# One change to a two-layer routed feed-forward kernel: order of its first stage's tables, context turns and low parts, of the loads and turns at the passage to the second layer, and of its last products

## The chip, the cores and the metric

Trainium2, one core. The metric is the device time in us of one execution of the program; lower is better. The engines are TensorE (PE), VectorE (DVE), ScalarE (ACT), GpSimd (POOL) and SyncE (SP, which issues DMAs).

## The reference

Two residual layers on x (2048 rows of 512, fp32):

```
x = x + xattn(layernorm(x))       # token id picks one of 4 experts, weights = ctx[e] (512 x 512)
    # y = (silu(h ctx[e]^T) * (h ctx[e]^T)) ctx[e]^T ; out = y where expert == e
x = x + ffn(layernorm(x))
    # routed: top 2 of 8 experts (512 -> 2 x 352 -> 512), capacity 640 rows each, softmax weights
    # shared: silu(h Wg) * (h Wu), 1408 wide, then down to 512, for all rows
```

## The kernel before

Every fp32 product is made of three passes over a high and a low part: ACT copies a value to the high part, DVE subtracts it for the low part, and PE runs (low, high), (high, low), (high, high), each over 4 chunks of 128. There is no scheduler: each engine has its program written out by hand, with semaphores between them.

*First stage.* Rows are sorted by expert into 19 tiles of 128 (`GT` = 19). DVE counts members with PE (L1212 to L1213, scan L763), gets each token's slot, and writes two one-hot tables into `area_b`: `pick1` (L781) over lanes and `vals1` (L785 over columns, L787 times the token number). 16 matmuls (L1232) turn them into the table of tokens by position; three DVE operations (L806 to L808) give `get1`, which POOL's gathers (L444) use. `position_table` (L813 to L818) gives `put1` for the scatters (L452). Between these the context's four 512 x 512 matrices land in `acc`, PE transposes them in 8 turns of 8 transposes (`turn_ctx`, L1224) through three bank pairs, ACT copies the high parts and DVE makes the low parts (`lo_ctx`). `keep_warm` (L1263) runs matmuls whose output nobody reads.

Per tile k: gather, statistics (L822 to L824), root on POOL (L459, L461), norm (L834), turn of h1 (L1241), high and low part, z (`z_of`, 12 matmuls L1251), SiLU (L606), product with z (`times_u`, L847), turn of a1, y (`y_of`), x1 = x + y (L862), its statistics, norm (L856), and a scatter of x1 and h2 to `xh_rows` in DRAM, in token order. PE's loop step i does turn of a1(i), z(i+1), turn of h1(i+2), y(i). The first z's and y(0) stand ahead of the loop.

*Passage.* SP loads h2 back in four blocks of four tiles (`load_h2`, L359, spread so that DVE's 32 x 32 transposes suffice) once the tiles before are stored, and x1 (`load_x1`, L364) into `acc`, where it stays. DVE turns tile u of h2 (`turn_h2`, L868) in banks 6 and 7, ACT and DVE copy the parts. Block 3 lands in `rows`, which is free only after the last tile. The shared part is 11 x 4 blocks n: gate and up (L1315), SiLU (L647), product (L987), high and low part, down (L1346), four additions on DVE (L957). Blocks 0 to 3 are tiles 0-3, 4-7, 8-11, 12-15 of h2; PE waits ahead of block n for the high parts of its four tiles and ahead of its second pass for their low parts.

```
def turns_of(n):
    return (((), ()), ((), ()), ((12, 13), (14, 15)))[n] if isinstance(n, int) and n < 3 else ((), ())
```

gives the h2 tiles whose high parts ACT makes within block n, ahead of and behind its copy of the product.

*Rest.* Tables of the second routing are computed between blocks, then 8 experts run on gathered rows, with sums (L1156) and stores (L518) to the output. The program ends with the last expert's `down_part`s (L1441), split into chunks 0 and 1 (`early_down`) and 2 (`late_down`).

## Time and profile before

| | |
|---|---|
| median of 3 runs | 788.48 us (787.15 to 788.64) |
| profiled execution | 787.27 us, span 785.2 us |
| PE busy | 766.5 us (98%) |
| DVE busy | 512.5 us (65%) |
| ACT busy | 227.9 us (29%) |
| POOL busy | 254.4 us (32%) |
| mean granted clock | 0.995 |

Times in the views are us from the start of the span. "Busy" counts an engine from the start to the end of its instructions. A row of the timeline gives start, length, engine, line, operation, output and inputs, and in brackets the idle time before it and who ended it; x2 means that two neighbours of one kind are merged. The granted clock is the share of full speed at which PE was allowed to run.

### The profile page before, as it was taken

The page shows a single profiled execution, that of the slowest core. Times are in us where ns is not written, and L with a number is a line of the kernel's source. Part 1 is how long each engine was busy: PE and PEld are TensorE (multiplying, and loading weights), DVE is VectorE, ACT ScalarE, POOL GpSimd, SP SyncE. Part 2 cuts the span into 40 slices and gives each one's busy share as a digit, 9 for nine tenths or more (in the row PEclk, how much of TensorE's full clock was granted, in tenths as well). Part 3 has the DMA queues.
Part 4 walks back from the last instruction along what each step waited for, and adds up shares of the span by engine and source line. Part 5 has one row for each costly group of instructions (what it writes and reads, how often), then busy time and mean ns, then how long its engine had stood idle before and what let it go on. Part 6 is the DMA issues. An engine that isn't in the chain of part 4 may idle for free.

```text
span 785.2 us, 12764 instructions
## 1 busy us (share of the span) xinstructions
PE 766.5 (98%) x3884; PEld 654.4 (83%) x3885; DVE 512.5 (65%) x940; ACT 227.9 (29%) x422; POOL 254.4 (32%) x325
## 2 busy tenths in 40 slices
PE   6899999979999999999999999999999999999997
PEld 6688888767788888888888888889999999999996
DVE  7788899973365777755464554786666666757632
ACT  4222333422121321112212122333443433433411
POOL 2555543300053000044343000075354343453342
PEclk9999999999999999999999999999999999999999
DMA  8332652580101101088999201257665755756422
GB/s 291 114 127 95 175 148 94 154 233 23 40 4 46 40 1 42 4 228 236 266 252 252 67 1 39 72 212 248 206 180 170 219 168 160 217 157 206 128 73 74
DMA packets 99120, 107.19 MB, mean 137 GB/s; under 512 B 20398, under 2 KB 76718, under 8 KB 99088
## 3 DMA queue, kind: packets, MB, share of 16 engines
q0 software_dynamic: 18896, 57.72, 23.4%
q1 hardware_dynamic: 80192, 49.07, 22.2%
q8 instruction: 16, 0.26, 0.1%
q14 instruction: 16, 0.13, 0.1%
HBM read 75.16 MB, written 35.28 MB: 141 GB/s over the span
## 4 chain that ended last, share of the span: by engine, by line
PE 91%; DVE 5%; DMA 1%; issue 1%; POOL 1%; ACT 0%; SPq 0%; DVEq 0%; POOLq 0%; ACTq 0%
PE ps L1315 29%; PE ps L1428 21%; PE ps L1346 15%; PE ps L1251 11%; PE ps L1441 11%; PE ps L1241 2%; DVE area_b L742 1%; PE ps L1357 1%; DMA rows<-xh_rows 1%; DVE area_a L742 1%; DVE ps L868 1%; PE ps L1373 0%; POOL acc L444 0%; PE ps L1224 0%; PE ps L1263 0%
## 5 line engine op out<-in xcount | busy, mean ns | idle before, releaser
L1315 PE MATMUL ps<-area_b,area_a 128*128 128x512 f32 x1032 | 244.7, 393 | 4.0 <-ACT area_b L571 3.5
L1315 PEld LDWEIGHTS ps<-area_b,area_a 128*128 128x128 f32 x1032 | 195.2, 190 | 46.1 <-ACT area_b L571 4.0
L1428 PE MATMUL ps<-area_a 128*128 (+5 forms) x1152 | 173.7, 308 | 0.0
L1428 PEld LDWEIGHTS ps<-area_a 128*128 128x128 f32 (+1 forms) x1152 | 168.3, 180 | 5.6
L1346 PE MATMUL ps<-area_a 128*128 128x512 f32 x528 | 126.9, 389 | 0.0
L1346 PEld LDWEIGHTS ps<-area_a 128*128 128x128 f32 x528 | 99.0, 188 | 21.0 <-DVE area_a L742 0.4
L1251 PE MATMUL ps<-area_a,area_b 128*128 x456 | 114.7, 400 | 1.8 <-ACT area_b L571 1.0
L957 DVE TENSOR_TENSOR acc<-acc,ps 128x512 f32<-128x512 f32 x176 | 114.9, 682 | 0.0
L987 DVE TENSOR_TENSOR gated<-gated,ps 128x512 f32<-128x512 f32 x44 | 30.2, 687 | 120.2 <-PE ps L1315 120.2
L1251 PEld LDWEIGHTS ps<-area_a,area_b 128*128 128x128 f32 x456 | 82.8, 188 | 19.3 <-issue 2.7
L1441 PE MATMUL ps<-area_b 128*128 (+2 forms) x360 | 88.8, 395 | 0.0
L494 POOL DMA_INDIRECT rows<-xh_rows,pos x40 | 42.4, 1059 | 135.3 <-DVE ve L1098 85.8
L518 POOL DMA_INDIRECT out_x<-acc,put x40 | 41.2, 1029 | 120.6 <-DVE acc L1156 86.2
L1441 PEld LDWEIGHTS ps<-area_b 128*128 128x128 f32 (+1 forms) x360 | 66.9, 189 | 13.0
L647 ACT ACTIVATE gated<-ps 128x512 f32<-128x512 f32 x44 | 26.3, 598 | 146.7 <-PE ps L1315 146.7
L742 DVE TENSOR_TENSOR area_a<-raw_u,area_a 128x512 fp32r<-128x512 f32 (+1 forms) x68 | 42.9, 659 | 26.0 <-ACT area_a L571 25.2
L571 ACT ACTIVATE area_a<-gated 128x512 fp32r<-128x512 f32 x44 | 27.9, 633 | 100.0 <-DVE gated L987 99.0
L1146 DVE TENSOR_TENSOR gated<-gated,ps 128x256 f32<-128x256 f32 (+3 forms) x48 | 23.1, 482 | 50.7 <-PE ps L1428 50.7
L511 POOL DMA_INDIRECT acc<-out_x,get x40 | 42.4, 1061 | 27.1 <-DMA out_x<-acc,put 14.7
L571 ACT ACTIVATE area_b<-gated 128x256 fp32r<-128x256 f32 (+3 forms) x48 | 22.6, 471 | 93.6 <-DVE gated L1146 93.6
L571 ACT ACTIVATE area_b<-ps 128x512 fp32r<-128x512 f32 x54 | 31.3, 596 | 56.6 <-PE ps L1241 49.1
L571 ACT ACTIVATE area_a<-raw_u 128x512 fp32r (+3 forms) x68 | 38.4, 599 | 19.0 <-PE ps L1315 17.4
(160 smaller groups left out, 665.7 us busy)
## 6 DMA issues: line engine op xcount, KB each, us to landing
g_rows<-rows SPq DMA_DIRECT2D x160, 64.0 KB, 3.0
rows<-g_rows POOLq DMA_DIRECT2D x40, 256.0 KB, 5.3
raw_u<-in_L_ffn_w_up_gate SPq DMA_DIRECT2D x32, 256.0 KB, 3.7
raw_u<-n_L_ffn_shared_w_up_gate SPq DMA_DIRECT2D x22, 256.0 KB, 3.6
acc<-in_ctx SPq DMA_DIRECT2D x4, 1024.0 KB, 8.8
acc<-xh_rows SPq DMA_DIRECT2D x4, 1024.0 KB, 10.1
raw_d<-in_L_ffn_w_down SPq DMA_DIRECT2D x16, 256.0 KB, 4.6
acc<-xh_rows SPq DMA_DIRECT2D x12, 256.0 KB, 4.5
```

The source lines that it names most:

```text
L494: pool.indirect_dma_start(g_in[:, t], None, half_rows, bass.IndirectOffsetOnAxis(ap=pos2[:, w:w + 1], axis=0), bounds_check=2 * T - 1, oob ...
L511: pool.indirect_dma_start(out_new[:, t], None, of, bass.IndirectOffsetOnAxis(ap=get2[:, w:w + 1], axis=0), bounds_check=T - 1, oob_is_err= ...
L518: pool.indirect_dma_start(of, bass.IndirectOffsetOnAxis(ap=put2[:, w:w + 1], axis=0), out_new[:, t], None, bounds_check=T - 1, oob_is_err= ...
L571: act.activation(dst, src, ACT.Copy).then_inc(signal, 1)
L742: dve.tensor_tensor(dst, src, hi.bitcast(F32), ALU.subtract).then_inc(signal, 1)
L957: dve.tensor_tensor(y, y, ps[:, 2 + t, :], ALU.add).then_inc(s_add, 1)
L987: dve.tensor_tensor(gated[:, b % 2], gated[:, b % 2], ps[:, 1, :], ALU.mult).then_inc(s_mul, 1)
L1251: mm = pe.matmul(ps[:, bank, :], lhs[:, a, k, :], area_a[:, bass.ds(e * (2 * KD * D) + (b * KD + k) * D, D)], start=(n == 0), stop=(n == 3 ...
L1315: mm = pe.matmul(ps[:, g, :], weights[:, g, w, k, :], h2_t[:, b, m, k, :], start=(i == 0), stop=(i == 3 * KD - 1))
L1346: mm = pe.matmul(ps[:, 2 + t, :], a2_t[:, b % 2, a, t * P:(t + 1) * P], sh_d[:, w, :], start=(i == 0), stop=(i == 2))
L1428: mm = pe.matmul(ps[0:m, g, 0:n], up_w[:, c, g, w, k, 0:m], g_t[:, e % 2, a, k, t0 * P:t1 * P], start=(i == 0), stop=(i == 3 * KD - 1))
L1441: mm = pe.matmul(ps[:, 2 + t % 4, :], a3_t[0:CH[c], c, a, t * P:(t + 1) * P], dn_w[0:CH[c], e % 2, c, w, :], start=(a == LO and c == 0), s ...
```

## The change

At the start: the column one-hots come first and the lane one-hots in two halves; their product with the token (now token - 2048, so that one addition gives the table) and both small tables move from DVE to POOL, which reads a copy (`found_s`) of what PE found; the context's turns use eight listed bank pairs, one of them split, and the eighth turn stands behind `keep_warm`; PE runs z(1) ahead of the turn of a1(0) into bank 6, and turns h1(2) behind y(0); POOL's gathers and roots are interleaved differently. At the passage: x1's blocks 2 and 1 are loaded ahead of h2's block 3, and x1's block 3 waits for turn 13; turn 9 moves behind the norm of tile 17 and the low part of a1(18), and ACT's copy 8 behind a1(18); ACT makes the copies of tiles 12 and 13 in block 1, of 14 and 15 ahead of its copy in block 2; DVE makes the low parts of 14 and 15 right behind the product. At the end: `late_down(3)` stands ahead of `early_down(4)`.

```diff
@@ -53,7 +53,7 @@
 def turns_of(n):
-    return (((), ()), ((), ()), ((12, 13), (14, 15)))[n] if isinstance(n, int) and n < 3 else ((), ())
+    return (((), ()), ((), (12, 13)), ((14, 15), ()))[n] if isinstance(n, int) and n < 3 else ((), ())
@@ -81,7 +81,10 @@
     ROUTING = 5
     FIRST_UP = 8
     TURNS = 10
-    CTX_BANK = [0, 2, 6]
+    CTX_BANK = [0, 4, 6, 0, 4, 6, 1, 4]
+    SPLIT_CTX = 6
+    Z1_BANK = 6
+    CTX_FREE = [0, 0, 0, 1, 2, 3, 4, 5]
@@ -370,11 +390,12 @@
             load_h2(2)
             hold(s_tt, 2 * BT)
             load_x1(0)
-            hold(s_x1, GT)
-            load_h2(3)
-            load_x1(1)
             hold(s_tt, 3 * BT)
             load_x1(2)
+            hold(s_x1, GT)
+            load_x1(1)
+            load_h2(3)
+            hold(s_tt, 3 * BT + 1)
             load_x1(3)
@@ -466,17 +487,57 @@
             def root2(k):
                 root(s_st2, mv2, ve2, s_ve2, rstd2, s_rs2, k)
...
+                pool.wait_ge(s_found, 1)
+                link(pool.tensor_scalar(pos_f[:, :], pos_f[:, :], -float(T), 1.0, ALU.add, ALU.mult))
+                link(pool.tensor_tensor(pos_f[:, :], pos_f[:, :], found_s[:, :], ALU.mult))
+                pool.tensor_scalar(put1[:, :], pos_f[:, :], float(T), 1.0, ALU.add, ALU.mult).then_inc(s_tab1, 1)
+            pool.wait_ge(s_val1, 1)
+            pool.tensor_tensor(vals1[:, :, 0, :], vals1[:, :, 1, :].bitcast(F32),
+                               tok_less_t[:, :].unsqueeze(2).to_broadcast([P, NT, G]), ALU.mult).then_inc(s_val1, 1)
+            tile_experts()
             pool.wait_ge(s_tab1, 1)
             gather(0)
             gather(1)
             root1(0)
             gather(2)
+            root1(1)
             gather(3)
-            root1(1)
-            for k in range(4, 8):
-                gather(k)
+            position_table()
+            gather(4)
             root1(2)
+            gather(5)
+            gather(6)
             root1(3)
+            gather(7)
             pool.wait_ge(s_tab1, 2)
@@ -602,17 +677,21 @@
...
-            for i in range(-2, GT - 1):
+                    act_hi_h1(i + 2)
+            act_step(-2)
+            hi_ctx(EC * 2 - 1)
+            act_step(-1)
+            act_silu(1, 1, Z1_BANK)
+            act_hi_a1(0)
+            act_hi_h1(2)
+            for i in range(1, GT - 1):
                 act_step(i)
             hi_h2(7)
+            act_step(GT - 1)
             hi_h2(8)
-            act_step(GT - 1)
             hi_h2(9)
             hi_h2(10)
@@ -778,45 +857,27 @@
...
-            dve.tensor_tensor(pick1[:, :, :], lane[:, :].unsqueeze(1).to_broadcast([P, NT, P]),
-                              lane_i[:, :].unsqueeze(2).to_broadcast([P, NT, P]), ALU.is_equal).then_inc(s_pick1, 1)
             G = GT + 1
             dve.wait_ge(s_col, 1)
-            link(dve.tensor_tensor(vals1[:, :, 1, :], lane[:, 0:G].unsqueeze(1).to_broadcast([P, NT, G]),
-                                   col_i[:, :].unsqueeze(2).to_broadcast([P, NT, G]), ALU.is_equal))
-            dve.tensor_tensor(vals1[:, :, 0, :], vals1[:, :, 1, :].bitcast(F32),
-                              tok_pj[:, :].unsqueeze(2).to_broadcast([P, NT, G]), ALU.mult).then_inc(s_pick1, 1)
...
+            dve.tensor_tensor(vals1[:, :, 1, :], lane[:, 0:G].unsqueeze(1).to_broadcast([P, NT, G]),
+                              col_i[:, :].unsqueeze(2).to_broadcast([P, NT, G]), ALU.is_equal).then_inc(s_val1, 1)
+            half = [P, NT // 2, P]
+            for j in (0, NT // 2):
+                dve.tensor_tensor(pick1[:, j:j + NT // 2, :], lane[:, :].unsqueeze(1).to_broadcast(half),
+                                  lane_i[:, j:j + NT // 2].unsqueeze(2).to_broadcast(half),
+                                  ALU.is_equal).then_inc(s_pick1, 1)
...
-            for n in range(2):
-                lo_ctx(n)
...
+            lo_ctx(0)
             dve.wait_ge(s_perm1, 1)
-            found = ps[:, 5, 0:2 * G].rearrange("p (w c) -> p w c", w=2)
-            link(dve.tensor_scalar(put1_f[:, :], found[:, 1], -float(T), float(T), ALU.mult, ALU.add))
-            link(dve.tensor_tensor(put1_f[:, :], put1_f[:, :], found[:, 0], ALU.add))
-            dve.tensor_scalar(get1[:, :], put1_f[:, :], float(T - 1), None, ALU.min).then_inc(s_tab1, 1)
...
+            found = ps[:, 3, 256:256 + 2 * G].rearrange("p (w c) -> p w c", w=2)
+            dve.tensor_scalar(get1[:, :], found[:, 0], float(T), float(T - 1), ALU.add, ALU.min).then_inc(s_tab1, 1)
+            link(dve.tensor_scalar(put1_f[:, :], found[:, 0], float(T), None, ALU.add))
+            dve.tensor_copy(found_s[:, :], found[:, 1]).then_inc(s_found, 1)
@@ -903,18 +964,27 @@
                     x1_of(i)
                 dve_rest(i)
-            for n in range(2, EC * 2 - 2):
+            for n in range(1, 4):
                 lo_ctx(n)
+            stats_x(0)
+            lo_ctx(4)
+            norm_x(0)
+            stats_x(1)
+            lo_h1(0)
+            lo_ctx(5)
+            norm_x(1)
+            lo_ctx(6)
+            lo_ctx(7)
+            lo_h1(1)
+            times_u(0)
+            stats_x(2)
+            lo_a1(0)
+            norm_x(2)
+            times_u(1, 1, Z1_BANK)
+            stats_x(3)
+            lo_h1(2)
             dve.wait_ge(s_pad, 1)
-            dve_step(-4)
-            lo_ctx(EC * 2 - 2)
-            norm_x(0)
-            lo_ctx(EC * 2 - 1)
-            lo_h1(0)
-            stats_x(1)
-            for i in range(-2, GT - 2):
-                if i == 0:
-                    position_table()
+            for i in range(GT - 2):
                 dve_step(i)
@@ -967,14 +1037,14 @@
                 if isinstance(n, int) and n == 0:
                     lo_h2(10)
                     lo_h2(11)
+                if isinstance(n, int) and n == 2:
+                    lo_h2(14)
+                    lo_h2(15)
...
             def h2_late(n):
                 if isinstance(n, int) and n == 1:
                     turn_h2(12)
                     turn_h2(13)
-                if isinstance(n, int) and n == 2:
-                    lo_h2(14)
-                    lo_h2(15)
@@ -1105,9 +1175,9 @@
             x1_of(GT - 2)
             stats_x1(GT - 2)
             lo_h2(7)
-            turn_h2(9)
             norm_x1(GT - 2)
             lo_a1(GT - 1)
+            turn_h2(9)
             lo_h2(8)
             turn_h2(10)
             lo_h2(9)
@@ -1209,30 +1279,34 @@
...
-                if n >= 3:
-                    pe.wait_ge(s_ctl, n - 2)
+                after(pe, s_ctl, CTX_FREE[n])
+                if n == SPLIT_CTX:
+                    pe.wait_ge(s_found, 1)
...
-            for n in range(3):
+            for n in range(2):
                 turn_ctx(n)
-            pe.wait_ge(s_pick1, 2)
+            pe.wait_ge(s_val1, 2)
             for j in range(NT):
-                mm = pe.matmul(ps[:, 5, 0:2 * (GT + 1)], pick1[:, j, :], vals1[:, j].rearrange("p w c -> p (w c)"),
+                if j % (NT // 2) == 0:
+                    pe.wait_ge(s_pick1, 1 + j // (NT // 2))
+                mm = pe.matmul(ps[:, 3, 256:256 + 2 * (GT + 1)], pick1[:, j, :], vals1[:, j].rearrange("p w c -> p (w c)"),
                                start=(j == 0), stop=(j == NT - 1))
             mm.then_inc(s_perm1, 1)
-            for n in range(3, EC * 2):
+            for n in range(2, EC * 2 - 1):
@@ -1284,7 +1358,7 @@
                     expert = tile_expert(i)
                     turn_a1(i)
                 if isinstance(i, int) and i == -1:
-                    pe.wait_ge(s_ctl, EC * 2)
+                    pe.wait_ge(s_ctl, next_expert * 2 + 3)
@@ -1294,11 +1368,19 @@
...
-            keep_warm(4, 12)
-            pe.wait_ge(s_ctl, EC * 2 - 1)
+            keep_warm(2, 3)
+            turn_ctx(EC * 2 - 1)
+            pe.wait_ge(s_tile, 1)
             pe_step(-2)
-            for i in range(-1, 1):
-                pe_step(i)
+            pe_step(-1)
+            next_expert, expert = tile_expert(1), tile_expert(0)
+            pe.wait_ge(s_ctl, EC * 2 + 1)
+            z_of(1, next_expert, Z1_BANK)
+            turn_a1(0)
+            y_of(0, expert)
+            pe.wait_ge(s_h1, 3)
+            pe.wait_ge(s_lo1, 2)
+            turn(0, h1).then_inc(s_t1, 1)
             with pe.Fori(1, GT - 2) as i:
                 pe_step(i)
@@ -1478,8 +1560,8 @@
             early_down(2)
             early_down(3)
             late_down(2)
+            late_down(3)
             early_down(4)
-            late_down(3)
             late_down(4)
```

The moves on which the prediction rests, as DVE's program has them; the lines of the two kernels differ (742 is 821 now, 868 is 929, 822 is 883, 834 is 895, 856 is 917, 957 is 1027, 987 is 1057). `ps` is PSUM.

DVE in the last tiles, from tile 17's statistics on, before (`area_b` at 128x4x128 is a low part of h2, at 128x512 of a1):

```order
L822 BN_STATS part2<-rows 128x6 [waits h2_ready,x1_ready]
L824 BN_AGGR mv2<-part2 128x2 [waits part2_ready]
L742 TENSOR_TENSOR area_b<-ps,area_b 128x4x128 [waits h2_hi]
L868 STREAM_TRANSPOSE ps<-acc 128x512 [waits h2_lo,h2_block_landed2]
L856 TENSOR_SCALAR rows<-rows,mv2,rstd2 128x4x4x32 [waits rstd2_ready]
L742 TENSOR_TENSOR area_b<-ps,area_b 128x512 [waits a1_hi]
L742 TENSOR_TENSOR area_b<-ps,area_b 128x4x128 [waits h2_hi]
L868 STREAM_TRANSPOSE ps<-acc 128x512 [waits h2_lo,h2_block_landed2]
```

and now:

```order
L883 BN_STATS part2<-rows 128x6 [waits h2_ready,x1_ready]
L885 BN_AGGR mv2<-part2 128x2 [waits part2_ready]
L821 TENSOR_TENSOR area_b<-ps,area_b 128x4x128 [waits h2_hi]
L917 TENSOR_SCALAR rows<-rows,mv2,rstd2 128x4x4x32 [waits rstd2_ready]
L821 TENSOR_TENSOR area_b<-ps,area_b 128x512 [waits a1_hi]
L929 STREAM_TRANSPOSE ps<-acc 128x512 [waits h2_lo,h2_block_landed2]
L821 TENSOR_TENSOR area_b<-ps,area_b 128x4x128 [waits h2_hi]
L929 STREAM_TRANSPOSE ps<-acc 128x512 [waits h2_lo,h2_block_landed2]
```

Turn 9 (STREAM_TRANSPOSE) stood ahead of the norm, which waits for the root, and now stands behind the norm and a1's low part.

DVE in block 2 of the shared part, from turn 15 (`rows` holds h2's block 3) on, before:

```order
L868 STREAM_TRANSPOSE ps<-rows 128x512 [waits h2_lo,h2_block_landed3]
L987 TENSOR_TENSOR gated<-gated,ps 128x512 [waits up_ready,silu2_ready]
L957 TENSOR_TENSOR acc<-acc,ps 128x512 [waits down_ready,x1_block_landed1]
L957 TENSOR_TENSOR acc<-acc,ps 128x512 [waits down_ready]
L742 TENSOR_TENSOR area_a<-gated,area_a 128x512 [waits a2_hi]
L957 TENSOR_TENSOR acc<-acc,ps 128x512 [waits down_ready] x2
L742 TENSOR_TENSOR area_b<-ps,area_b 128x4x128 [waits h2_hi] x2
```

and now:

```order
L929 STREAM_TRANSPOSE ps<-rows 128x512 [waits h2_lo,h2_block_landed3]
L1057 TENSOR_TENSOR gated<-gated,ps 128x512 [waits up_ready,silu2_ready]
L821 TENSOR_TENSOR area_b<-ps,area_b 128x4x128 [waits h2_hi] x2
L1027 TENSOR_TENSOR acc<-acc,ps 128x512 [waits down_ready,x1_block_landed1]
L1027 TENSOR_TENSOR acc<-acc,ps 128x512 [waits down_ready]
L821 TENSOR_TENSOR area_a<-gated,area_a 128x512 [waits a2_hi]
L1027 TENSOR_TENSOR acc<-acc,ps 128x512 [waits down_ready] x2
```

The two low parts of h2 tiles 14 and 15 stood behind all of the block's additions and now stand right behind its product.

DVE at the start, from the gather's table on (`area_a` is a low part of the context), before:

```order
L808 TENSOR_SCALAR get1<-put1_f 128x20 [waits dve_table_step]
L742 TENSOR_TENSOR area_a<-ps,area_a 128x1024 [waits ctx_hi] x4
L822 BN_STATS part1<-acc 128x6 [waits x_rows_landed0,row_pads_cleared]
L824 BN_AGGR mv1<-part1 128x2 [waits part1_ready]
L742 TENSOR_TENSOR area_a<-ps,area_a 128x1024 [waits ctx_hi]
L834 TENSOR_SCALAR rows<-acc,mv1,rstd1 128x512 [waits rstd1_ready]
L742 TENSOR_TENSOR area_a<-ps,area_a 128x1024 [waits ctx_hi]
L742 TENSOR_TENSOR area_b<-ps,area_b 128x512 [waits h1_hi]
L822 BN_STATS part1<-acc 128x6 [waits h1_ready,x_rows_landed1]
L824 BN_AGGR mv1<-part1 128x2 [waits part1_ready]
L834 TENSOR_SCALAR rows<-acc,mv1,rstd1 128x512 [waits h1_transposed,rstd1_ready]
```

and now:

```order
L880 COPY found_s<-ps 128x20 [waits dve_table_step]
L821 TENSOR_TENSOR area_a<-ps,area_a 128x1024 [waits ctx_hi] x3
L883 BN_STATS part1<-acc 128x6 [waits x_rows_landed0]
L885 BN_AGGR mv1<-part1 128x2 [waits part1_ready]
L821 TENSOR_TENSOR area_a<-ps,area_a 128x1024 [waits ctx_hi]
L895 TENSOR_SCALAR rows<-acc,mv1,rstd1 128x512 [waits rstd1_ready]
L883 BN_STATS part1<-acc 128x6 [waits h1_ready,x_rows_landed1]
L885 BN_AGGR mv1<-part1 128x2 [waits part1_ready]
L821 TENSOR_TENSOR area_b<-ps,area_b 128x512 [waits h1_hi]
L821 TENSOR_TENSOR area_a<-ps,area_a 128x1024 [waits ctx_hi]
L895 TENSOR_SCALAR rows<-acc,mv1,rstd1 128x512 [waits h1_transposed,rstd1_ready]
L821 TENSOR_TENSOR area_a<-ps,area_a 128x512 [waits ctx_hi]
```

Ahead of h1's first norm stood seven low parts of the context, and now five; ahead of its second stood all eight, now six, and two more pieces stand between that norm and the low part of h1(1).

## Rows read from the trace of the kernel before

**Rows 1.** Busy time by stretches, whole core; the granted clock is third from the end.
```profile
4.30:6.60 2.30, 0.00 (x0) 0.00 (x0) 1.99 (x11) 0.00 (x0) 0.00 (x0) 1.00 1.01 368
...
174.00:176.00 2.00, 1.53 (x5) 0.68 (x3) 1.93 (x4) 0.00 (x0) 0.00 (x0) 0.50 0.28 61
...
250.00:500.00 250.00, 250.00 (x1122) 207.66 (x1121) 150.50 (x269) 53.60 (x87) 45.14 (x45) 1.00 0.40 112
```

**Rows 2.** Timeline of the passage, PE: start us, us, engine, line, operation, releaser.
```profile
173.44 2.07 PE L1315 MATMUL ps<-area_b,area_a 128*128 128x512 f32 x4 [3.55 <-ACT area_b L571]
...
175.98 6.85 PE L1315 MATMUL ps<-area_b,area_a 128*128 128x512 f32 x20 [0.47 <-DVE area_b L742]
...
182.67 2.66 PE L1346 MATMUL ps<-area_a 128*128 128x512 f32 x11
```

**Rows 3.** Timeline of the passage, DVE and ACT.
```profile
166.85 1.32 DVE L868 STREAM_TRANSPOSE ps<-rows 128x512 f32<-128x512 f32 x2 [3.96 <-DMA rows<-xh_rows]
...
171.09 0.67 DVE L987 TENSOR_TENSOR gated<-gated,ps 128x512 f32<-128x512 f32 x1
...
172.32 1.07 ACT L571 ACTIVATE area_b<-ps 128x512 fp32r<-128x512 f32 x2
...
174.66 1.27 DVE L742 TENSOR_TENSOR area_b<-ps,area_b 128x512 fp32r<-128x512 f32 x2
```

**Rows 4.** Passage: timeline (two rows), then the chain of waits (two rows).
```profile
146.81 0.73 DVE L868 STREAM_TRANSPOSE ps<-acc 128x512 f32<-128x512 f32 x1
146.81 0.57 POOL L461 TENSOR_TENSOR rstd<-ve,expo 128x1 f32<-128x1 f32 x1
...
156.16 2.12 DMA xh_rows<-rows,put
...
159.82 7.01 DMA rows<-xh_rows
```

**Rows 5.** Time to landing: block 3's last two loads; stores of tiles 16 and 15.
```profile
DMA to landing us min/median/max: 5.0/6.0/7.0
...
DMA to landing us min/median/max: 3.7/3.7/3.7
...
DMA to landing us min/median/max: 6.2/6.2/6.2
```

**Rows 6.** Timeline of the start, all engines.
```profile
6.86 2.29 DVE L781 TENSOR_TENSOR area_b<-lane,lane_i 128x2048 fp32r<-128x2048 f32 x1
...
10.09 1.94 ACT L571 ACTIVATE area_a<-ps 128x1024 fp32r<-128x1024 f32 x2 [0.37 <-PE ps L1224]
...
10.69 1.94 PE L1232 MATMUL ps<-area_b 128*128 128x40 f32 x16
...
13.49 0.18 DVE L808 TENSOR_SCALAR get<-put_f 128x20 int32<-128x20 f32 x1
...
13.57 4.68 DVE L742 TENSOR_TENSOR area_a<-ps,area_a 128x1024 fp32r<-128x1024 f32 x4
...
14.60 1.21 POOL L444 DMA_INDIRECT acc<-in_x,get  x1 [11.76 <-PE ps L1224]
...
22.54 3.06 PE L1251 MATMUL ps<-area_a,area_b 128*128 x12 [0.96 <-ACT area_b L571]
...
35.05 3.04 PE L1251 MATMUL ps<-area_a,area_b 128*128 x12
```

**Rows 7.** Timeline of the passage, the same POOL operation twice.
```profile
146.55 0.19 POOL L459 TENSOR_SCALAR ve<-mv 128x1 f32<-128x1 f32 x1
...
153.54 0.53 POOL L459 TENSOR_SCALAR ve<-mv 128x1 f32<-128x1 f32 x1 [3.69 <-DVE mv L824]
```

**Rows 8.** Timeline of the end, DVE's last sums and POOL's last stores.
```profile
779.81 1.44 DVE L1156 SCALAR_TENSOR_TENSOR acc<-ps,slot_w,acc 128x512 f32<-128x512 f32 x2 [1.31 <-PE ps L1441]
...
781.36 0.97 POOL L518 DMA_INDIRECT out_x<-acc,put  x1 [1.09 <-DVE acc L1156]
...
782.63 0.97 POOL L518 DMA_INDIRECT out_x<-acc,put  x1 [0.30 <-issue]
```

100 lines of the change are left out of this document (64 added, 36 removed).

## The prediction

> **What bounds the kernel now.** I read the busy time by stretches first, then who TensorE (PE) waited for, then the timeline at the three places that the change touches. From 250 to 500 us PE is busy for all of 250 us, 1122 matmuls at 0.223 us each [rows 1]; the profile table says 98% of the whole span. So a microsecond counts only where PE stands still or runs slowly, and what is gained there is kept to the end. There are three such places. At the start PE waits for tables, context and the first tiles until the second z starts in the loop's rhythm. At the passage to the shared blocks it waits 3.55 us for the turned rows of block 3 and 0.47 us for their low parts [rows 2], and this is dearer than it looks: the granted clock is 0.50 from 174 to 176 us [rows 1], the lower of its two levels, 1.2 GHz, so that 4 matmuls take 2.07 us and 20 take 6.85 us [rows 2], where 24 at 0.223 us would take 5.4 us. From 4.3 to 6.6 us PE also did nothing and the clock stayed at 1.00 [rows 1]; after the 3.55 us it fell. At the end, the last store waits behind DVE's last two weighted sums.
>
> **The passage: what is late next.** The chain is: the store of the last tile (2.12 us in flight), the four loads of block 3, the last issued at 159.82 us and 7.01 us in flight [rows 4], two turns at 166.85 us, two more with low parts between them, the product of block 2 at 171.09 us, ACT's high copies of tiles 14 and 15 from 172.32 us, which wait for ACT's own copy behind that product, and DVE's low parts of these tiles from 174.66 us, which wait behind four additions and a low part [rows 3].
>
> (a) Turn 9 moves behind the norm of tile 17 and the low part of a1. The norm can't start earlier, as its root ends at 146.81 + 0.57 = 147.38 us on POOL, and turn 9, from 146.81 us, filled just that wait [rows 4]. So y(18) gains nothing (0.05 us at most), and DVE has the turn's 0.65 us (two take 1.32 us [rows 3]) to do afterwards, in a stretch where it has no other gap. x1 of tile 18 and all behind it come 0.65 us later: **-0.65 us on the chain**, not on PE.
>
> (b) The loads of x1 change places: those of blocks 2 and 1 go out at some 152 us, ahead of block 3's instead of behind. Block 3's no longer share the engines with them, but the last tile's store now does. The last of four block 3 loads took 7.0 us, the fastest of the last pair 5.0 us [rows 5]; with nothing behind it I take 5.25 us, with 5.0 and 7.0 as bounds. The store took 2.12 us alone [rows 4]; one beside the load of x1's block 0 took 3.7 us and one beside a load of spread rows 6.2 us [rows 5]. x1 loads are what it meets now, so I take 3.7 us, bounds 2.1 and 6.2. Store at 156.16 + 0.65 us, stored at 160.5 us; from stored to the fourth issue it was 159.82 - (156.16 + 2.12) = 1.54 us [rows 4], so 162.05 us; landed at **167.3 us**, against 166.83 us. The new order of loads by itself pays for itself nearly, and no more.
>
> (c) The turns. From the landing L to the product it was 4.25 us, and that stays. Now ACT's high copies 14 and 15 stand ahead of its copy of a2, so the second ends one copy (0.6 us) behind turn 15, at L + 5.05 us; the low parts come straight behind the product (0.67 us), 1.27 us for both, done at L + 6.2 us [rows 3]. Before it was L + 6.6 and L + 9.1 us. PE is free from 173.44 - 3.55 = 169.89 us. With L = 167.3 us it starts its 4 matmuls at 172.4 us, an idle time of 2.5 us against 3.55 us, and the 20 at 173.5 us, and the next group at 173.5 + 20 x 0.223 = 178.0 us if the clock stays up, as it did over 2.3 us. Before, that group started at 182.67 us [rows 2]. **Gain 4.7 us**. The high copies of 12 and 13 now stand ahead of a SiLU on ACT; it ends at L + 2.6 us and is needed by the product at L + 4.25 us: nothing. x1's block 3 now waits for turn 13, some 168 us, and is first added four blocks on, behind more than 10 us of PE's work: nothing.
>
> **The start.** (d) One context turn fewer stands ahead of the permutation: it can begin where ACT's second copy does, 10.09 us, and takes 1.94 us [rows 6]: 12.03 us. DVE then needs one operation for the gather's table instead of three: done at 12.27 us, against 13.49 + 0.18 = 13.67 us, so the first gather goes at 13.2 us instead of 14.60 us. From there to the first z it was 22.54 - 14.60 = 7.94 us [rows 6], which gives 21.1 us, and 0.4 us more as the last context turn now stands ahead of the turn of h1: 21.5 us, 1.0 us earlier. (e) But the low parts of the context, 4.68 / 4 = 1.17 us each [rows 6], were done before the first z; now three of them (5 to 7) are still to come, with the low part and the norm of h1 tiles 0 and 1 between them. From 21.3 us DVE has 3.6 us of context and some 1.25 us of h1 to do, 26.1 us, and the second z waits for all of it: 26.2 us. (f) Then the second z stands ahead of the turn of a1, and y(0) waits for SiLU and high copy on ACT behind it, 26.2 + 3.0 + 1.35 = 30.55 us; and the turn of h1(2), now behind y(0), has its high copy uncovered: 2.85 us of y(0), 0.6 us of turn, 0.6 of copy, some lag, z(2) at 34.9 us. The trace has it at 35.05 us [rows 6]. **Gain 0.15 us**, bounds -1.2 and +1.2 us: three new waits of about 1 us each eat the earlier gather. POOL's tables (some 15 operations of 20 columns, each 0.2 us and more by the 0.19 us of one column [rows 7]) lie in its waits for statistics; if that cover went, gather 4 would be later, which is first read in the loop: nothing. The product of one-hots and tokens on POOL starts at 7.4 us and PE is not free until 10.09 us: hidden whether it takes 0.19 us (the one-column row) or 2.29 us (DVE's for 2048 columns [rows 6]); I take 0.8 us.
>
> One row speaks against this move. A POOL operation of 0.19 us took 0.53 us at 153.54 us [rows 7], while DVE ran an operation with both inputs in SBUF. The Trainium skill (SBUF — State Buffer, Who interferes with whom) says that a DVE instruction with two SBUF inputs and a GpSimd one that reads SBUF exclude each other for a whole instruction; by that rule the trace agrees, and POOL's product would wait for one or both halves of the one-hots, two such inputs each. That is the second rival below.
>
> **The end.** (g) Chunk 2 of tile 3 now comes straight behind that of tile 2. DVE's last two sums took 1.44 us from 779.81 us, POOL started the first of their stores at 781.36 us, 0.8 us behind its sum, and the second, 0.30 us behind the first, at 782.63 us [rows 8]. With the first sum done earlier the last store waits for its own sum alone: 781.25 + 0.8 = 782.05 us. **Gain 0.55 us.**
>
> Sum: 4.7 + 0.15 + 0.55 = 5.4 us off the profiled execution (787.27 us around a span of 785.2 us), 781.9 us. The median of the three runs is 1.2 us above it, so I forecast 788.48 - 5.4 = **783.1 us**.
>
> **Rivals.**
> 1. Block 3 lands early: the store isn't slowed (2.1 us) and the last load takes 5.0 us. L = 165.45 us, PE starts at 170.55 and 171.65 us, done at 176.1 us, gain 6.55 us instead of 4.7: **781.2 us**. For it: the x1 loads may be over before the store moves its rows. Against: two loads of 1 MB begin only at 152 us.
> 2. POOL's product is held by DVE until both halves of the one-hots are done (7.4 + 2.3 = 9.7 us) and the permutation starts at 10.6 instead of 10.09 us; the gather and all behind it follow: **783.6 us**. For it: the row of 0.53 us. Against: a single row, and POOL may come in between the halves.
> 3. The idle time stays above that of the trace's fall of the clock: L = 168.6 us (last load 6.5 us), PE starts at 173.7 us, and from there it is 9.0 us at the lower clock as before (182.67 - 173.44 = 9.23 less 0.2): 182.7 us, no gain at the passage: **787.8 us**.
> 4. Slower: the last tile's store, in the midst of 2 MB of x1, takes the 6.2 us that one beside another load did, and the last load its 7.0 us. L = 171.55 us, PE starts at 176.65 us, done at 185.65 us, 3.0 us later than now, less 0.7 us of (d) to (g): **790.8 us**. It decides from a landing at 169.3 us on, where gain and loss meet. Against: x1's 3.7 us row.
> That the change doesn't do what it says is no rival: in the order of instructions all moves are there.
>
> **How the numbers follow.** Forecast 0.54, early landing 0.14, POOL held 0.10, clock falls 0.14, slower 0.08. A measurement of this kernel can tell some 0.2%, 1.6 us. Faster by more than that: the first three, less a little of the first where the start loses its 1.2 us, 0.77; within it: 0.14; slower: 0.09. The range goes from 780.3 us, the early landing with 0.9 us more at the start, up to 787.6 us, just short of the case with the fallen clock; it leaves out that case's upper half and the slower one.
>
> **What would show it.** In the profile of the changed kernel: the last block 3 load lands about 0.5 us later than before relative to y(18), x1 of tile 18 about 0.65 us later; PE's idle time ahead of the last first-pass block is 2 to 3 us with the clock at 1.00; the group of down matmuls behind it starts about 4.7 us earlier; the second z waits for DVE's low part of the context; and z(2) starts within 1 us of 35 us. I am wrong if the clock still falls at the passage, if the loop's rhythm starts 2 us earlier or later, or if PE has a new idle time of over 1 us behind 185 us.

## The result and the profile after

The changed kernel takes 786.52 us (median of 11 runs, 783.56 to 789.75) against 789.18 us for the kernel before on the same chip (11 runs, 787.15 to 792.95), a ratio of 0.9969 with a 95% interval of 0.9956 to 0.9982: **faster by 0.3%, some 2.5 us**, where the forecast had 5.4 us off and 783.1 us. The profiled execution took 784.63 us around a span of 782.9 us, against 785.2 us. In its trace the 2.3 us of the span lie so: 1.0 us lost at the start (the first group of up matmuls, gate and up of block 0, begins at 151.65 instead of 150.63 us), 2.8 us gained at the passage (it is 1.74 us ahead behind it) and 0.56 us at the end.

**The passage.** Timeline of the changed kernel, PE (start us, us, engine, line, operation, idle time and releaser in brackets):

```profile
151.65 2.88 PE L1397 MATMUL ps<-area_b 128*128 128x512 f32 x12
...
157.65 2.97 PE L1397 MATMUL ps<-area_b,area_a 128*128 128x512 f32 x12 [0.26 <-DVE gated L1057]
...
160.46 2.88 PE L1428 MATMUL ps<-area_a 128*128 128x512 f32 x12
...
173.85 7.25 PE L1397 MATMUL ps<-area_b,area_a 128*128 128x512 f32 x24 [2.35 <-ACT area_b L632]
...
180.93 2.88 PE L1428 MATMUL ps<-area_a 128*128 128x512 f32 x12
```

In the trace of before, the same first up and first down groups:

```profile
150.63 2.88 PE L1315 MATMUL ps<-area_b 128*128 128x512 f32 x12
...
158.85 2.88 PE L1346 MATMUL ps<-area_a 128*128 128x512 f32 x12
```

The chain of waits of the changed kernel in the same stretch, the store of the last tile and the last load of block 3:

```profile
157.76 3.36 DMA xh_rows<-rows,put
...
162.67 6.15 DMA rows<-xh_rows
```

And the busy time by stretches (from:to, length, then busy us and count of PE, PEld, DVE, ACT, POOL, and the granted clock, DMA share and GB/s):

```profile
173.00:174.00 1.00, 0.15 (x1) 0.15 (x1) 1.00 (x3) 0.80 (x2) 0.00 (x0) 0.82 1.06 392
...
174.00:176.00 2.00, 2.00 (x5) 1.62 (x6) 2.00 (x4) 0.40 (x1) 0.00 (x0) 0.50 0.77 60
...
176.00:178.00 2.00, 2.00 (x8) 1.53 (x8) 1.92 (x4) 0.00 (x0) 0.00 (x0) 0.74 1.08 301
```

The standstill for block 3's rows is 2.35 us, where [rows 2] had 3.55 us and the forecast 2.5 us. The store took 3.36 us (forecast 3.7) and the last load 6.15 us (forecast 5.25). But the clock did not stay up: it is at 0.50 from 174 to 176 us and comes back only in the stretch behind. The 24 matmuls take 7.25 us; at the upper level 24 of them take 5.60 us in the same trace. The next group starts at 180.93 instead of 182.67 us [rows 2]. And there is a wait that was not there before: 0.26 us ahead of the row at 157.65 us; from first up to first down it is 8.81 us now, 8.22 us before.

**The start.** Timeline of the changed kernel, with the time to landing of the first gather behind its row:

```profile
6.72 3.45 PE L1296 MATMUL ps<-ident,acc 128*128 128x128 f32 x16 [2.31 <-DMA acc<-in_ctx]
...
7.42 2.89 DVE L866 TENSOR_TENSOR area_b<-lane,lane_i 128x1024 fp32r<-128x1024 f32 x2
...
7.58 1.63 POOL L524 TENSOR_TENSOR area_b<-area_b,tok_less_t 128x320 fp32r<-128x320 f32 x1 [4.76 <-DVE area_b L862]
...
11.90 0.18 DVE L878 TENSOR_SCALAR get<-ps 128x20 int32<-128x20 f32 x1 [0.46 <-PE ps L1306]
...
13.05 1.29 POOL L465 DMA_INDIRECT acc<-in_x,get  x1 [1.03 <-PE ps L1296]
...
DMA to landing us min/median/max: 5.2/5.2/5.2
...
18.31 0.69 DVE L883 BATCH_NORM_STATS2 part<-acc 128x6 f32<-128x512 f32 x1 [2.06 <-DMA acc<-in_x,get]
...
20.38 1.09 PE L1296 MATMUL ps<-ident,acc 128*128 128x128 f32 x8 [2.27 <-DVE area_a L821]
...
22.88 3.02 PE L1325 MATMUL ps<-area_a,area_b 128*128 x12 [0.96 <-ACT area_b L632]
...
27.41 2.99 PE L1325 MATMUL ps<-area_a,area_b 128*128 x12 [1.08 <-DVE area_a L821]
...
31.68 2.99 PE L1325 MATMUL ps<-area_a,area_b 128*128 x12 [0.84 <-ACT area_b L632]
...
35.89 3.00 PE L1325 MATMUL ps<-area_a,area_b 128*128 x12 [0.35 <-ACT area_b L632]
```

The gather went out at 13.05 us, as forecast (13.2), but its rows took 5.2 us to land, where those of before took 3.6 us, so DVE's first statistics start at 18.31 us, where they started before. The first z then is 0.34 us later than in [rows 6] and not 1.0 us earlier, the second at 27.41 (forecast 26.2), y(0) at 31.68 (30.55) and the third z at 35.89 us (34.9). Each is 1.0 to 1.4 us behind its forecast: in the main one term carried through a chain whose later steps have about the lengths that the forecast gave them.

**The end.** Timeline of the changed kernel, DVE's last sums and POOL's stores:

```profile
775.98 1.44 DVE L1226 SCALAR_TENSOR_TENSOR acc<-ps,slot_w,acc 128x512 f32<-128x512 f32 x2 [1.68 <-PE ps L1523]
...
777.53 0.97 POOL L579 DMA_INDIRECT out_x<-acc,put  x1 [6.61 <-DVE acc L1226]
...
778.76 0.75 DVE L1226 SCALAR_TENSOR_TENSOR acc<-ps,slot_w,acc 128x512 f32<-128x512 f32 x1 [1.33 <-PE ps L1523]
...
778.81 0.97 POOL L579 DMA_INDIRECT out_x<-acc,put  x1 [0.30 <-issue]
...
780.30 0.97 POOL L579 DMA_INDIRECT out_x<-acc,put  x1 [0.52 <-issue]
```

The second and third last sums are a pair now and the last one stands alone at 778.76 us; the last store goes at 780.30 us, behind its own sum. From the down group at 180.93 us to the end of the span it is 602.0 us, from that at 182.67 us [rows 2] it was 602.5 us: 0.56 us gained.

### The profile page after: what moved, and what is told of

The parts are those of the page before. It is cut to its first block, busy times and chain, and to the rows that moved or that the text cites. A ratio compares the mean times of both kernels' runs of the same rounds, so it can differ in the third digit from the quotient of the medians.

```text
span 782.9 us, 12757 instructions
## 1 busy us (share of the span) xinstructions
PE 763.6 (98%) x3875; PEld 652.4 (83%) x3876; DVE 510.6 (65%) x930; ACT 227.5 (29%) x423; POOL 259.8 (33%) x341
## 4 chain that ended last, share of the span: by engine, by line
PE 92%; DVE 3%; DMA 3%; issue 1%; POOL 1%; ACT 1%; SPq 0%; DVEq 0%; POOLq 0%; ACTq 0%
PE ps L1397 29%; PE ps L1510 22%; PE ps L1428 15%; PE ps L1325 12%; PE ps L1523 10%; PE ps L1315 2%; PE ps L1439 1%; DVE area_b L821 1%; DMA rows<-xh_rows 1%; PE ps L1296 1%; DMA acc<-in_ctx 1%; DVE area_a L821 1%; DMA acc<-in_x,get 1%; DVE ps L929 1%; PE ps L1455 0%
## 5 line engine op out<-in xcount | busy, mean ns | idle before, releaser
L555 POOL DMA_INDIRECT rows<-xh_rows,pos x40 | 40.8, 1020 | 136.3 <-DVE ve L1168 86.0
L821 DVE TENSOR_TENSOR area_a<-raw_u,area_a 128x512 fp32r<-128x512 f32 (+1 forms) x68 | 42.9, 660 | 21.5 <-ACT area_a L632 20.7
L586 POOL DMA_INDIRECT out_x<-acc,tok_i x16 | 17.0, 1062 | 84.3 <-DVE acc L1027 81.2
```

The costliest lines, as they stand in the source:

```text
L555: pool.indirect_dma_start(g_in[:, t], None, half_rows, bass.IndirectOffsetOnAxis(ap=pos2[:, w:w + 1], axis=0), bounds_check=2 * T - 1, oob ...
L821: dve.tensor_tensor(dst, src, hi.bitcast(F32), ALU.subtract).then_inc(signal, 1)
```

## The experiments

All ratios are to the kernel before, run on the same chip at the same time. The table has the stations of each profiled execution in us: the start of the third z; of the first group of down matmuls in the passage; PE's standstill right ahead of the block 3 matmuls (behind the extra ones where there are any); the time of those 24 matmuls in their rows; the start of the group behind them; the span.

| kernel | ratio (95%) | third z | first down | standstill | 24 matmuls | next group | span |
|---|---|---|---|---|---|---|---|
| before | 1 | 35.05 | 158.85 | 3.55, 0.47 | 2.07, 6.85 | 182.67 | 785.2 |
| changed | 0.9969 (0.9956 to 0.9982) | 35.89 | 160.46 | 2.35 | 7.25 | 180.93 | 782.9 |
| 1 copies alone | 0.9940 (0.9927 to 0.9953) | 35.82 | 159.62 | 2.15 | 7.59 | 180.24 | 782.7 |
| 2 old start | 0.9959 (0.9947 to 0.9971) | 35.62 | 160.03 | 2.19 | 7.54 | 180.65 | 782.5 |
| 3 turn 9 back | 0.9961 (0.9948 to 0.9974) | 37.07 | 161.06 | 2.27 | 7.57 | 181.78 | 783.7 |
| 4 warm passage | 0.9959 (0.9944 to 0.9974) | 36.33 | 160.91 | 0.41 | 5.98 | 180.15 | 782.0 |
| 5 weights held | 0.9955 (0.9936 to 0.9974) | 34.73 | 159.30 | 2.80 | 7.58 | 180.55 | 782.4 |
| 6 warm start | 0.9962 (0.9947 to 0.9977) | 36.10 | 160.68 | 2.36 | 6.01 | 179.93 | 781.8 |
| 7 old loads | 0.9955 (0.9941 to 0.9970) | 37.15 | 161.75 | 0.56 | 5.98 | 179.18 | 781.6 |
| 8 old start, warm passage | 0.9938 (0.9926 to 0.9950) | 35.59 | 159.60 | 0.29 | 5.95 | 178.58 | 780.5 |
| 9 start alone | 1.0023 (1.0011 to 1.0034) | 38.67 | 162.67 | 3.73, 0.96 | 1.59, 7.12 | 186.94 | 789.4 |
| 10 late product | one run | 37.68 | 162.29 | 2.04 | 7.32 | 182.53 | 784.4 |
| 11 four parts | 0.9929 (0.9915 to 0.9943) | 36.91 | 160.94 | 0 | 6.01 | 179.56 | 785.0 |
| 12 and warm start | **0.9909** (0.9896 to 0.9922) | 33.81 | 157.84 | 0 | 6.01 | 176.52 | 778.4 |
| 13 old start, all aids | 0.9922 (0.9909 to 0.9936) | 35.06 | 158.87 | 0 | 5.60 | 177.00 | 779.0 |
| 14 as 12, new loads | 0.9909 (0.9895 to 0.9922) | 34.18 | 158.17 | 0.41 | 5.99 | 177.42 | 779.3 |

With the new end it is 601.9 to 602.0 us from the next group to the end of the span, in all but two traces (602.4 us in 7, 605.4 us in 11); with the old end it is 602.5 us (before, 1 and 9). So a station in the table can be read as time of the whole kernel.

**1. The copies alone.** The kernel before, with the new order of high and low copies only:

```diff
-    return (((), ()), ((), ()), ((12, 13), (14, 15)))[n] ...
+    return (((), ()), ((), (12, 13)), ((14, 15), ()))[n] ...
...
 def h2_middle(n):
...
+    if isinstance(n, int) and n == 2:
+        lo_h2(14)
+        lo_h2(15)
```
(and the two low parts gone from `h2_late`.)

> The kernel before with one edit alone: the high copies of tiles 14 and 15 ahead of ACT's copy of a2, those of 12 and 13 one block earlier, and DVE's low parts of 14 and 15 straight behind the product. The loads, and so the landing at 166.8 us, stay as before. TensorE has its high copies at landing + 5.05 us, so 171.9 us, and stands idle for 2.0 to 2.2 us in the place of 3.55. Theory (what is lost by the slow clock depends on the idle time, and 2.35 us cost 1.65 us in the changed kernel): a fall of the clock of 1.0 to 1.65 us at most, the next group of down matmuls at 178.5 to 179.1 us instead of 182.67, 3.5 to 4.2 us faster than before. Rival (the forecast's own: an idle time of this length leaves the clock up): group at 177.5 us, 5.2 us faster. Second rival: DVE's moved low parts hold up its additions, and the gain is under 2 us.

```profile
172.82 7.59 PE L1315 MATMUL ps<-area_b,area_a 128*128 128x512 f32 x24 [2.15 <-ACT area_b L571]
```

The standstill was 2.15 us, and the clock fell all the same: 7.59 us for the 24 matmuls. That is the theory, not the forecast's "clock stays up". From first down to next group it is 20.62 us against 23.82 us before: 3.2 us gained. The one edit makes 783.7 us (median of 5), better than the whole change: the two intervals do not touch.

**2. Old start, new passage and end.** The kernel before with the diff's passage and end.

> The kernel before with the changed passage (turn 9 late, loads of x1 in the new order, new order of high and low copies) and the changed end, but the whole old start. Theory (start, passage and end add up; the start costs 0.84 us at z(2), 0.99 us at the passage's door): the third z at 35.05 us as before, 2.7 us gained at the passage, 0.56 us at the end, a span of 781.9 to 782.0 us, about 1 us shorter than the changed kernel's. Rival: the stages do not add up, since the passage's idle time hangs on how the landing and TensorE stand to each other, and the span is within 0.4 us of the changed kernel's 782.9.

The end gives its 0.6 us again, but the first down group comes 8.84 us behind the first up group, against 8.24 us in experiment 1 (up groups at 151.19 and 151.38 us). What differs between the two ahead of that point is turn 9 and the order of x1's loads; experiment 3 tells them apart. The span of 782.5 us is 0.4 us below the changed kernel's and not the 1 us of the theory, which the rival had; the ratio is 0.001 below, within what the intervals leave open.

**3. Turn 9 ahead of the norm again.** The changed kernel with

```diff
             lo_h2(7)
+            turn_h2(9)
             norm_x1(GT - 2)
             lo_a1(GT - 1)
-            turn_h2(9)
```

> The changed kernel with one edit: DVE's turn of tile 9 is back ahead of the norm of tile 17, as before the change. Theory: the turn costs nothing there, since DVE waits for the root anyway, and everything DVE does behind it comes 0.65 us earlier: TensorE's waits of about 0.25 us each in blocks 0 and 1 of the passage go, the first down group starts 0.5 to 0.6 us earlier (159.9 instead of 160.46 us), the last store goes 0.65 us earlier, block 3 lands at about 168.2 instead of 168.83 us, the idle time stays at 2.3 us, and the span is 0.6 us shorter than the changed kernel's. Rival: these small waits come from the start's later phase and not from the turn: nothing changes by more than 0.2 us.

```profile
155.53 5.70 PE L1397 MATMUL ps<-area_b,area_a 128*128 128x512 f32 x24
...
161.06 2.88 PE L1428 MATMUL ps<-area_a 128*128 128x512 f32 x12
...
10.14 3.58 PE L1306 MATMUL ps<-area_b 128*128 128x40 f32 x16
```

The up group's 24 matmuls run through without the wait (5.70 us from 155.53 us), and from first up (152.81 us) to first down it is 8.25 us; with turn 9 late it was 8.81 us in the changed kernel, 8.84 and 8.83 us in experiments 2 and 4. The chain behind gains as much: from first up to the block 3 matmuls it is 21.57 us, against 22.20 us in the changed kernel. So the late turn costs **0.6 us, in PE's work ahead of the standstill and on the chain that ends it**; only the second reaches the end, as PE waits for block 3 in any case. Half of it went to a slower clock (7.57 us for the 24 matmuls instead of 7.25), so the next group is 0.3 us nearer to first up. The total showed no gain, the profile's because this execution started 1.2 us late, the ratio's within what the intervals leave open. The third row says where: the permutation's 16 matmuls took 3.58 us in the place of 1.94 [rows 6], so PE still ran at its lower level (the same matmuls, nearly twice the time), though the clock column says 1.00 there.

**4. Extra matmuls in the standstill.** The changed kernel with

```diff
+                    if n == 3:
+                        pe.wait_ge(s_sl, 3)
+                        keep_warm(0, 8)
                     if 0 < n < NB:
                         pe.wait_ge(s_tth, (n + 1) * BT)
```

> The changed kernel with eight extra matmuls of 512 columns into bank 0, which is overwritten after them, ahead of TensorE's wait for the high copies of block 3; their results are used by nothing. Theory: the idle time is what makes the granted clock fall. With 1.8 us of the 2.35 us filled the clock stays at its upper level, the 24 matmuls behind take 5.6 us instead of 7.25, the next down group starts at 179.3 instead of 180.93 us, and the span is 1.6 us shorter than the changed kernel's. Rival: the clock falls there for another reason than the standstill (the whole chip's load at that moment), and the 24 matmuls still take 7 us or more. Second rival: the extra matmuls hold up the real ones by up to 0.3 us.

```profile
171.82 2.11 PE L1337 MATMUL ps<-area_a 128*128 128x512 f32 x8
...
174.33 5.98 PE L1397 MATMUL ps<-area_b,area_a 128*128 128x512 f32 x24 [0.41 <-ACT area_b L632]
...
180.15 2.88 PE L1428 MATMUL ps<-area_a 128*128 128x512 f32 x12
...
174.00:180.00 6.00, 5.67 (x24) 4.42 (x25) 5.09 (x9) 2.01 (x4) 0.00 (x0) 1.00 0.76 170
```

The clock stays at 1.00 and 24 matmuls take 5.98 us, their 0.41 us of standstill apart. From first down to next group it is 19.24 us against 20.47 us in the changed kernel. Nothing but the eight matmuls differs, and the other runs agree: the mean clock is 0.999 or more in five of six, in two of eleven runs of the changed kernel. **Where the standstill is filled the clock stays up, worth 1.2 to 1.6 us in the traces.** Experiment 6 shows that the standstill alone does not always bring it down. In the ratio the gain is 0.001, less than the intervals can tell.

**5. The shared weights held.** The changed kernel with one line on SyncE:

```diff
+            sp.wait_ge(s_xin[0], 16)
             load_shared(0)
             load_shared(1)
```

> The changed kernel with one edit: SyncE waits for the first gather's rows before it issues the loads of the shared experts' weights, which in the changed kernel are issued from 5.93 us and keep the DMA engines busy until some 17 us. Theory (the first gather is issued 1.5 us earlier than before and lands no earlier, since it stands in line with 3 MB of weights that no one needs yet): it lands within 3.7 us or less of its issue instead of 5.2, DVE's statistics of tile 0 start at 16.5 to 17 us instead of 18.31, the first z at about 21.5 and the third z at 34.5 instead of 35.89 us, the span 1.2 us shorter than the changed kernel's. Rival: the gather is slow by itself when it is issued earlier (its rows, not its company), and it still takes 5 us. Second rival: the context turns and DVE's low parts, not the gather, then set the first z, and under 0.5 us is gained.

```profile
DMA to landing us min/median/max: 3.6/3.6/3.6
...
17.12 0.69 DVE L884 BATCH_NORM_STATS2 part<-acc 128x6 f32<-128x512 f32 x1 [0.44 <-DMA acc<-in_x,get]
...
21.69 3.11 PE L1326 MATMUL ps<-area_a,area_b 128*128 x12 [0.96 <-ACT area_b L633]
...
34.73 3.00 PE L1326 MATMUL ps<-area_a,area_b 128*128 x12 [0.35 <-ACT area_b L633]
```

The gather lands in 3.6 us, the first z is at 21.69 us (forecast for the changed kernel: 21.5) and the third at 34.73 us (34.9). **The start as forecast appears as soon as the gather has the DMA engines to itself.** Little came of it in this trace, as its standstill at the passage was longer (2.80 us): block 3 landed 8.8 us behind first down, for which the traces show no cause. The ratio of 0.9955 is 0.0014 below the changed kernel's, within what the intervals leave open, so the gain is one of the trace.

**6. Extra matmuls at the start.** The changed kernel with four ones-by-ones matmuls ahead of the counts and five behind them.

> The changed kernel with nine extra matmuls of ones by ones at the start (four before the counts, five behind them), whose result is overwritten unread. In the changed kernel's trace 16 context turns took 3.45 us at 6.72 us and 8 took 1.09 us at 20.38, though the clock column says 1.00 for both; in one run of the turn 9 experiment the 16 matmuls of the permutation took 3.58 us in the place of 1.94 and the first gather went out 1.9 us later. Theory: TensorE starts at the lower clock, and when it comes up depends on what the engine does from 2 to 7 us; with the extra matmuls the 16 turns take about 2.2 us, the permutation starts at some 9.2 us and takes 1.94 us or less, the get table is written at some 11.2 instead of 11.90 us. The first gather still lands at 18.3 us or later, because the loads fill the engines, so the third z moves by less than 0.3 us, but the runs scatter less. Rival: the slow turns come from something else (the first use of the bank, DMA writes into the same memory), and the 16 turns still take 3.4 us.

```profile
6.98 1.97 PE L1301 MATMUL ps<-ident,acc 128*128 128x128 f32 x16 [1.06 <-DMA acc<-in_ctx]
...
DMA to landing us min/median/max: 5.9/5.9/5.9
...
20.55 1.09 PE L1301 MATMUL ps<-ident,acc 128*128 128x128 f32 x8 [3.06 <-DVE area_a L821]
...
174.08 6.01 PE L1402 MATMUL ps<-area_b,area_a 128*128 128x512 f32 x24 [2.36 <-ACT area_b L632]
```

The turns take 1.97 us instead of 3.45: those of the changed kernel ran at the lower level. The gather goes out 0.5 us earlier, at 12.58 us, takes 5.9 us and lands at 18.5 us. Issued at 13.05 us it landed at 18.3, at 13.50 us (experiment 4) at 18.7 and at 14.91 us (experiment 3) at 18.5 us. **The landing was set by the load on the engines, not by the issue.** The scatter did not shrink, against the theory: 783.05 to 787.38 us in ten runs, those above 787 us at a mean clock of 0.993. The last two rows show something else: here standstills of 3.06 us (eight turns in 1.09 us behind it) and 2.36 us (24 matmuls in 6.01 us) left the clock up, where 2.35 us in the changed kernel brought it down. So the length of a standstill doesn't decide alone.

**7. The loads in their old order** in the changed kernel.

> The changed kernel with SyncE's loads in the order of before (block 3's rows first, then x1 of blocks 1, 2 and 3). Theory: the order of loads only moves time from the last load to the last store: the store takes 2.1 instead of 3.36 us, the last load of block 3 7.0 to 7.2 instead of 6.15, the landing counted from the first down group stays within 0.25 us, and so do the idle time of 2.35 us and the span. Rival: the new order is what keeps the landing from coming later: the landing and the span are 0.6 us later or more.

```profile
159.01 2.16 DMA xh_rows<-rows,put
...
162.72 5.61 DMA rows<-xh_rows
```

The store went back to 2.16 us as expected, but the last load took 5.61 us, not 7.0 to 7.2 us as in the traces before and of experiments 1, 8 and 9; the standstill was 0.56 us, not 2.35 us, and the clock stayed up. Counted from first down, block 3 lands (start of turn 14) after 8.00 us before and 8.2 us in experiments 1, 8 and 9, but after 6.6 us here, 7.8 us in 11 and 12 and 6.45 us in 13: the old order scatters. With the new order it is 8.1 to 8.8 us in eight traces. Neither the theory (the same landing) nor the rival (a later one) came; the ratio can't be told from the changed kernel's.

**8. Old start, copies, new end, extra matmuls at the passage.**

> The kernel before with only the high and low copies in their new order, the new order of the last down groups, and eight extra matmuls ahead of TensorE's wait for block 3; the start, turn 9 and the loads are those of before. Theory (the parts add up): as the run with the copies alone (782.7 us span, 0.9940 of before), less 0.56 us at the end, less 1.2 to 1.6 us for the clock that stays up: a span of 780.6 to 781.0 us and a ratio of 0.9915 to 0.992. Rival: the extra matmuls only trade standstill for late starts, and the ratio is 0.993 or more.

Span about as expected, 780.5 us; the ratio of 0.9938 is the rival's, and stands where experiment 1's does. Its six runs lie close (782.19 to 783.31 us, all at 0.999 or 1.000). In experiment 1 only two of five runs were at the 0.997 of its profile. That suggests that the clock falls in part of the runs, so that the extra matmuls gain less over many runs than in a pair of traces; the other runs have no trace that would show it.

**9. The new start alone.** The changed kernel with passage and end set back.

> The change's new start alone: passage and end are those of before (of the passage only ACT's high copy of tile 8 stays behind that of a1). Theory (the first gather's earlier issue is worth nothing while the shared weights fill the engines, and the second and third z pay for the new order): the third z at 35.9 us or later, against 35.05 to 35.8 us in the profiles of the old start, and the kernel 0.8 us slower than before, a ratio of 1.001, in a few runs 2 us more, where the clock comes up late. Rival: the loss at the start is noise of one profile, and the ratio is within 0.0005 of 1 or below it.

The start alone is **slower, by 0.23%**, and its profile shows a second price. PE, and the granted clock from 21 to 27 us:

```profile
20.54 1.55 PE L1295 MATMUL ps<-ident,acc 128*128 128x128 f32 x8 [1.85 <-DVE area_a L820]
...
23.90 4.84 PE L1324 MATMUL ps<-area_a,area_b 128*128 x12 [0.96 <-ACT area_b L631]
...
21.00:27.00 6.00, 5.04 (x17) 4.04 (x16) 4.21 (x7) 1.51 (x2) 4.61 (x11) 0.50 0.48 126
```

DVE's low part, which stands behind the statistics that wait for the gather, holds up the last context turn; PE stands still for 1.85 us ahead of it, and here the clock falls: eight turns take 1.55 instead of 1.09 us, the first z 4.84 instead of 3.0 us, and the third z comes at 38.67 us. In the changed kernel's trace the same standstill was 2.27 us and the clock stayed up. The old start stands still nowhere between 12 and 21 us for more than half a microsecond, since twelve extra matmuls fill its last wait; the change keeps three.

**10. POOL's product behind both halves of the one-hots** (`pool.wait_ge(s_pick1, 2)` ahead of it).

> The changed kernel with GpSimd's product of one-hots and tokens held until DVE has written both halves of its one-hots. In the changed kernel the two overlapped: the product took 1.63 us, the two halves 2.89 us for what DVE did in 2.29 us before. Theory (they share a way to SBUF and slow each other, but neither waits for the other to end): alone the halves take 2.3 to 2.4 us, so DVE's first low part of the context can start at 9.8 instead of 10.23 us, and the product takes under 1.2 us; the permutation starts 0.6 to 1 us later than 9.92 us. Rival: 1.63 us is what GpSimd takes for 320 columns by itself, and the halves take 2.9 us because they are two instructions.

```profile
7.39 2.35 DVE L867 TENSOR_TENSOR area_b<-lane,lane_i 128x1024 fp32r<-128x1024 f32 x2
...
9.90 0.73 POOL L525 TENSOR_TENSOR area_b<-area_b,tok_less_t 128x320 fp32r<-128x320 f32 x1 [7.07 <-DVE area_b L867]
```

Alone the halves take 2.35 us and the product 0.73 us; side by side it was 2.89 and 1.63 us. The expectation's reading, that neither waits for the other, is not the best one: if DVE's first half (1.2 us from 7.42) ends at 8.6 us, the product at 9.2 us and the second half at 10.3 us, each is alone for its whole length, and both sums come out to 0.1 us. The permutation started at 10.68 us, 0.76 us later, as expected. The Trainium skill (SBUF — State Buffer, Who interferes with whom) calls the port pair that DVE and GpSimd share an exclusive lock; by that rule the trace agrees, the changed kernel's product having waited some 0.9 us for one half, not for two.

**11 and 12. The parts together.** The changed kernel with the edits of 3, 4, 5 and 7, and then with that of 6 too.

> The changed kernel with four edits tried one by one before: turn 9 back ahead of the norm, the order of loads of before, the shared weights held until the first gather has landed, and eight extra matmuls ahead of TensorE's wait for block 3. Theory (the parts add up): the third z at 34.7 us as with the held weights, the first down group 8.25 us behind the first up group, no fall of the clock at the passage, a span of 779.4 to 779.8 us, a median of 781.5 to 782 us and a ratio of 0.992, below the old start's 0.9938. Rival: the held weights or the old order of loads bring the landing of block 3 0.5 to 1.5 us nearer or farther, and the span is that of the old start, 780.5 us.

> The kernel of the run before this one with nine more extra matmuls at the start, so that the clock comes up at some 5 us instead of 10 us or later. Theory: the 16 turns take 2.0 instead of 3.5 us, the first gather goes out at 12.6 us and, with the weights held, lands 3.6 us later, at 16.2 instead of 17.1 us; the first z at 20.8 to 21 us, the third at 33.9 to 34.2 us, 0.5 to 0.8 us less in all. Rival: the longer standstill behind the context turns then lets the clock fall in some runs, as it may have done in the runs of 786 to 787 us with the extra matmuls at the start alone, and the median is no better while the runs scatter by 3 us or more.

In 11 the clock came up late at the start (the first z at 23.84 us, the third at 36.91 us against the expected 34.7), and the profiled run, its slowest (786.83 us), lost 3.5 us more in the routed part: at a mean clock of 0.999 its span is that much longer than the next group at 179.56 us makes it, and its chain holds a weight load that was 8.6 us in flight. What slowed that load stays open. Its median of 782.50 us and ratio of 0.9929 are near the expected 782 us and 0.992. Experiment 12, PE's rows:

```profile
20.74 3.00 PE L1330 MATMUL ps<-area_a,area_b 128*128 x12 [0.96 <-ACT area_b L632]
...
33.81 3.02 PE L1330 MATMUL ps<-area_a,area_b 128*128 x12 [0.35 <-ACT area_b L632]
...
168.72 1.98 PE L1342 MATMUL ps<-area_a 128*128 128x512 f32 x8
...
170.68 6.01 PE L1402 MATMUL ps<-area_b,area_a 128*128 128x512 f32 x24
...
176.52 2.88 PE L1433 MATMUL ps<-area_a 128*128 128x512 f32 x12
```

The first z is at 20.74, the third at 33.81 us, the eight matmuls fill the whole wait for block 3, and the median is **780.55 us, 0.9909**, with five runs between 779.96 and 781.59 us: 0.6% below the changed kernel, and the best here.

**13 and 14. What is the new start worth, and the new order of loads?** 13 is the old start with all aids (held weights, extra matmuls at both places, copies, end); 14 is 12 with the loads in the change's order.

> The old start with everything that helped the new one: the shared weights held until the first gather has landed, nine extra matmuls at the start, eight at the passage, the copies' new order and the new end; turn 9 and the loads as before. Theory (the new order of work at the start is worth something once its company is gone): in the old start the get table is not written before 13.4 us, the first gather goes out at 14.5 us and lands at 18.1 us, the third z at 34.5 to 35 us against 33.81 us with the new start, a span of 779.3 to 779.9 us and a ratio 0.001 to 0.0015 above the new start's 0.9909. Rival: the old start gains as much from the same two aids, the third z is at 34.0 us or earlier, and the ratio is within 0.0005 of the new start's.

> The best kernel so far (new start, held weights, extra matmuls at start and passage, turn 9 ahead of the norm, the loads of before) with one edit back to the change: SyncE's x1 loads in the new order. Theory: the store of the last tile takes 3.2 to 3.5 us instead of 2.1, the last block 3 load 6.0 to 6.4 instead of 7.0, the landing counted from the first down group is 8.2 to 8.4 us, 0.4 to 0.6 us later than in the kernel it is made from (7.83 us), and since the extra matmuls keep the clock up, the standstill behind them and the span grow by the same 0.3 to 0.6 us: a ratio of 0.9915. Rival: the order costs nothing, the ratio is within 0.0003 of 0.9909.

Third z at 35.06 us in 13 against 33.81 and 34.18 us in 12 and 14: the new order of work is worth about 1 us once nothing stands in its way, 0.0013 in the ratio, which is no more than the intervals can tell. The held weights gave the old start nothing: in 13 the gather, issued at 14.58 us, is read by DVE at 18.27 us, before at 18.29 us. In 14 the store took 3.37 us, the last load 6.20 us and the landing 8.42 us as expected, but the ratio is equal to that of 12. The new order of loads has no price that a run's time shows; the 0.4 us at the third z and the 0.6 us of landing in the trace rest on one trace each.

## Why the prediction was wrong

The sum was 5.4 us; the trace has 2.3 us. The 3.1 us between are 1.5 us of clock (c), 1.2 us at the start (d) and 0.4 us of landing (b).

**(c), "the clock stays up".** From the start of block 3's 24 matmuls to the next group the forecast had 5.6 us (172.4 to 178.0); it was 7.08 us (173.85 to 180.93). Experiment 4 shows that the clock stays up when the standstill is filled. The premise was faulty: the clock column's 1.00 at 4.3 to 6.6 us was taken for an idle time that the clock survived. The durations speak against it: 16 turns behind it take 3.45 us, 1.97 us in experiment 6. The clock had not come up yet, and the column did not show it. Rival 3 had the fall, but carried over the 9.0 us that the 24 matmuls took behind the longer standstill; they took 7.25 us.

**(d), the way from gather to first z, a size.** The table was written at 12.08 us (forecast 12.27) and the gather went at 13.05 us (13.2). The 7.94 us from there to the first z was carried over whole from the trace of before, and 3.6 us of it is the landing of a gather issued at 14.60 us, when the last shared weights then in flight had 2.9 us to go (they landed at 17.5 us). Issued 1.5 us earlier it took 5.2 us. Experiment 5 takes the weights away and gets 3.6 us and the forecast's start. In the sum it is 1.2 us: -1.02 us at the passage's door against +0.15, of which 0.99 us show at the third z already. The bound of 1.2 us a side that was given held.

**(b), the last load, a size.** Counted from first up, block 3 should have landed at 16.7 us (167.3 less 150.63) and landed at 17.2 us (168.83 less 151.65), before at 16.2 us: 1.0 us later than before, twice the forecast's 0.5. The load took 6.15 us for 5.25, the store 3.36 for 3.7; both lay within their bounds. So the new order of loads did not pay for itself in this trace.

**(a), "not on PE".** Its 0.65 us on the chain held (0.63 us in experiment 3). But the step followed the chain through x1 of tile 18 and missed what stands behind that tile's norm in DVE's queue: the product of block 0, for which PE waits. The row at 157.65 us has 0.26 us of it, first up to first down the whole 0.59 us. This costs nothing further here, as PE waits for block 3 behind it, but it hides a miss: **the idle time of 2.35 us for 2.5 was right by luck**, made 0.4 us longer by the landing and 0.6 us shorter by PE's own lateness.

**(e), (f), (g)** held within their sizes: second z waits 1.08 us for DVE's low part, y(0) 0.84 us for ACT; the end gives 0.56 for 0.55 us. That the copies carry the gain is shown by experiment 1: 3.2 us at the passage by themselves, of which the change as a whole keeps 2.8.

**Rival 2** (POOL held until both halves are done) did not come: the product slipped in between them, which the forecast named as what speaks against it. The slower rival had its landing limit at 169.3 us; it was 168.83 us.

What stays open: when exactly a standstill brings the clock down (2.27 us at the start of the changed kernel, 2.36 and 3.06 us did not; 1.85, 2.15, 2.27 us in experiment 3, and 2.35 us did), and why the last block 3 load takes 5.6 us in some traces of the old order and 7.2 us in others.

## What to carry to other kernels

A transfer's time to landing belongs to the moment at which it is issued: before moving one earlier, look at what the DMA engines carry then, and hold back what nobody needs yet. A standstill of TensorE of two to three and a half microseconds had two prices here, its length and a chance of 1.2 to 3.3 us of slow matmuls behind it; filling it with matmuls that nobody reads took away the second. An idle time that comes out as forecast proves neither of its ends: check when each came, from a mark ahead of both. And an operation moved back into a busy stretch is paid by everyone queued behind it, so list all the waiters of that engine there, not only the chain at hand.

## What was not expected of the hardware

The clock column reads 1.00 at the very start where the durations tell of the lower level: 16 context turns in 3.45 us there, 1.97 us with nine matmuls ahead of them. In the profiles of experiments 3, 7, 10 and 11 the lower level lasted through the permutation as well (3.6 us in the place of 1.94); in 3 and 7 the first z came 1.2 us later than in the changed kernel's. In 3 PE worked from 6.82 us on without a pause, and the 40 turns behind the permutation, to 20.5 us, still took 7.16 us, where 24 take 3.01 us in the changed kernel. Beside an operation of DVE with two SBUF inputs, POOL's three 20-column compares took 1.92 us instead of 0.96 us, the same as with the product.
